# Smaller groups of homes towards the end of a graph kernel, and window transposes in another PSUM bank

## The diff under test

The super of homes 20 to 23 becomes two pairs, and the pair 32, 33 two single homes: 15 supers, 231 tiles. The window's transposes go to `ps_A`, and the count matrices of the tile two after the super's last wait for the window to be added; the sums no longer do. Stores of a group's count matrices go by the tiles of its last super.

```diff
-SUPERS = [tuple(range(4 * s, 4 * s + 4)) for s in range(6)] + [(i, i + 1) for i in range(24, 34, 2)] + [(34,), (35,)]
+SUPERS = [tuple(range(4 * s, 4 * s + 4)) for s in range(5)] + [(i, i + 1) for i in range(20, 32, 2)] + [(i,) for i in range(32, 36)]
...
-assert STORED == 6 and all(len(SUPERS[s]) == UNITS for s in range(STORED))
...
+PIECES = [(g, at, FIRST_OF[SUPERS_OF[g][-1]] + (at + PIECE - 1) * len(SUPERS[SUPERS_OF[g][-1]]) // UNITS)
+          for g in range(STORED) for at in range(0, NB, PIECE)]
...
-            last = stored * PIECE + PIECE - 1
-            if last + AHEAD <= k and last < STORED * NB:
-                group, at = last // NB, last % NB - PIECE + 1
+            if stored < len(PIECES) and PIECES[stored][2] + AHEAD <= k:
+                group, at, last = PIECES[stored]
...
-                        made = ps_src[0:HW, :].rearrange("f (d c m) -> f d c m", d=2, c=2)[:, :, c0, :]
+                        made = ps_A[0:HW, :].rearrange("f (d c m) -> f d c m", d=2, c=2)[:, :, c0, :]
...
             if k >= 1:
                 pe.wait_ge(s_Ac, k)
+            if k - 2 in LAST_OF:
+                pe.wait_ge(s_wina, LAST_OF.index(k - 2) + 1)
...
             if k >= 1:
                 pe.wait_ge(s_acc, k)
-            if k == FIRST_OF[s] and s:
-                pe.wait_ge(s_wina, s)
...
         def turn_window(s):
             pe.wait_ge(s_winc, s + 1)
-            pe.wait_ge(s_acc, LAST_OF[s] + 1)
+            pe.wait_ge(s_Ac, min(NT, LAST_OF[s] + 2))
             for c in range(len(SUPERS[s])):
-                last = nc.tensor.transpose(ps_src[0:HW, c * P:(c + 1) * P], win_copy[:, c, :], ident[:, :])
+                last = nc.tensor.transpose(ps_A[0:HW, c * P:(c + 1) * P], win_copy[:, c, :], ident[:, :])
             last.then_inc(s_winn, 1)
```

More of the change, by code:

```diff
@@ L514, in sync_program @@
                 stored += 1
-        assert stored == STORED * NB // PIECE
+        assert stored == len(PIECES)
         for r in range(KEPT):
@@ L995, in add_window @@
                         to = hid_win[0:HW, i0 * HOME:i0 * HOME + 4 * HOME].rearrange("f (c m) -> f c m", c=2)[:, :, 0:P]
-                        made = ps_src[0:HW, :].rearrange("f (d c m) -> f d c m", d=2, c=2)[:, :, c0, :]
+                        made = ps_A[0:HW, :].rearrange("f (d c m) -> f d c m", d=2, c=2)[:, :, c0, :]
                     else:
                         to = hid_win[0:HW, i0 * HOME:i0 * HOME + P]
-                        made = ps_src[0:HW, c0 * P:(c0 + 1) * P]
+                        made = ps_A[0:HW, c0 * P:(c0 + 1) * P]
                     if odd:
```

## The program it belongs to

```python
flow_fwd = concatenate([x[dst], x[src], edge_attr])     # 32 + 32 + 16 columns
flow_bwd = concatenate([x[src], x[dst], edge_attr])
h = relu(flow @ Wf1 + bf1) @ Wf2 + bf2                  # 64, 64
flow_total = segment_sum(h, concatenate([dst, src]))
x = layernorm(x + relu(flow_total @ Wn1 + bn1) @ Wn2 + bn2)
neigh_mean = segment_sum(x[src], dst) / max(count, 1)
x = layernorm(x + relu(concatenate([x, neigh_mean]) @ W + b))
```

## Where the time went without the edit

| | before |
|---|---|
| median of 3 runs | 1274.64 us |
| profiled execution | 1276.09 us, span 1273.1 us |
| TensorE busy | 1026.3 us, 81% of the span |
| VectorE busy | 968.2 us, 76% |
| GpSimd busy | 831.0 us, 65% |
| granted TensorE clock, mean | 0.887 |
| share of the chain that ended last | GpSimd 62%, issue 20%, TensorE 12% |
| tiles | 229 in 13 supers |

### Profiler output for the unedited kernel

One profiled execution on the slowest core, in us unless ns is written; L12 is line 12 of the kernel. 1 busy time (PEld: TensorE's weight loads), 2 busy tenths in 40 slices (PEclk: granted clock), 3 DMA queues, 4 the chain that ended last, 5 costly groups with the idle time before them and its releaser, 6 DMA issues.

```text
span 1273.1 us, 45100 instructions
## 1 busy us (share of the span) xinstructions
PE 1026.3 (81%) x18475; PEld 965.8 (76%) x18475; DVE 968.2 (76%) x3462; ACT 574.4 (45%) x1030; POOL 831.0 (65%) x817
## 2 busy tenths in 40 slices
PE   4585619997868987888679877999988998988896
PEld 3473419997868977888679877999988998986555
DVE  7688868977766886697568667988998987886614
ACT  2540005564534544555346544665655665664110
POOL 2777777777777777777777777777777777400000
PEclk9556659998988998899789988999999999999597
DMA  5371012203211321322033103231211111102270
GB/s 207 105 268 30 21 28 76 67 20 96 71 36 49 82 52 35 81 61 62 14 83 79 42 15 88 65 79 47 48 37 37 36 23 40 26 14 116 123 238 16
DMA packets 129229, 86.28 MB, mean 68 GB/s; under 512 B 57108, under 2 KB 126203, under 8 KB 128632
## 3 DMA queue, kind: packets, MB, share of 16 engines
q1 hardware_dynamic: 101916, 69.51, 18.6%
q0 software_dynamic: 25792, 13.26, 4.6%
q10 hardware_dynamic: 1308, 0.55, 0.2%
HBM read 39.42 MB, written 43.82 MB: 65 GB/s over the span
## 4 chain that ended last, share of the span: by engine, by line
POOL 62%; issue 20%; PE 12%; DVE 4%; DMA 1%; ACT 1%; POOLq 0%; DVEq 0%; SPq 0%; ACTq 0%
POOL placed L556 62%; PE bank L1356 3%; PE bank L1257 1%; PE bank L1261 1%; PE bank L1259 1%; PE bank L1340 1%; PE bank L1331 1%; PE bank L1286 1%; PE bank L1238 1%; PE bank L1292 1%; DVE hot L953 1%; DMA place_list<-place_i 0%; PE bank L1400 0%; PE bank L1270 0%; ACT hid L657 0%
## 5 line engine op out<-in xcount | busy, mean ns | idle before, releaser
L556 POOL DMA_INDIRECT placed<-rows,places x797 | 817.0, 1025 | 260.8 <-issue 242.5
L953 DVE TENSOR_SCALAR hot<-number,tile 128x128 bf16<-128x128 uint16 x1800 | 352.5, 271 | 41.5 <-DMA tile<-placed 41.5
L647 ACT ACTIVATE hotT<-bank 128x1024 bf16<-128x1024 bf16 (+2 forms) x229 | 231.5, 1011 | 265.7 <-PE bank L1238 262.7
L1257 PE MATMUL bank<-V,hotT 128*128 128x128 bf16 x2700 | 305.4, 223 | 0.0
L1259 PE MATMUL bank<-U,hotT 128*128 128x128 bf16 x2700 | 304.1, 222 | 0.0
L1261 PE MATMUL bank<-Cw,rowT 128*128 128x128 bf16 x2700 | 303.1, 222 | 0.0
L962 DVE SCALAR_TENSOR_TENSOR hid_rest<-bank,hid 128x512 f32<-128x512 f32 (+2 forms) x229 | 155.7, 680 | 109.2 <-ACT hid L657 103.6
L657 ACT ACTIVATE hid<-bank 128x512 bf16<-128x512 f32 (+2 forms) x229 | 136.0, 594 | 224.9 <-PE bank L1261 212.5
L1286 PE MATMUL bank<-hid,hot 128*128 128x64 bf16 (+1 forms) x2700 | 121.1, 195 | 123.0 <-DVE hid L976 108.9
L1286 PEld LDWEIGHTS bank<-hid,hot 128*128 128x128 bf16 x2700 | 99.9, 99 | 128.3 <-DVE hid L976 113.3
L1257 PEld LDWEIGHTS bank<-V,hotT 128*128 128x128 bf16 x2700 | 195.1, 100 | 0.3
(11 more groups left out here) (210 smaller groups left out, 979.4 us busy)
## 6 DMA issues: line engine op xcount, KB each, us to landing
blocks_out<-A SPq DMA_DIRECT2D x30, 490.0 KB
A<-blocks_out SPq DMA_DIRECT2D x6, 2450.0 KB, 14.8
placed<-fill SPq DMA_DIRECT2D x9, 1600.0 KB, 12.8
tile<-placed SPq DMA_DIRECT2D x222, 64.0 KB
placed<-rows,places POOLq DMA_INDIRECT x797
ea_in<-in_edge_attr_dram SPq DMA_DIRECT2D x19, 184.0 KB
ea_in<-in_edge_attr_dram SPq DMA_DIRECT2D x11, 176.0 KB
ea_in<-in_edge_attr_dram SPq DMA_DIRECT2D x3, 192.0 KB
```

The lines of the kernel that those rows point to most:

```text
L556: pool.indirect_dma_start(out=placed, in_=rows[:, m % RR, c, :], in_offset=None, out_offset=bass.IndirectOffsetOnAxis(ap=index, axis=0)).t ...
L647: nc.scalar.activation(hotT[:, k % 2, 0:2 * n * P], ps_hotT[k % 2][:, 0:2 * n * P], ACT.Copy).then_inc(s_hotTc, 1)
L953: ins = v.tensor_scalar(hot[:, k % RH, side, c, :], number[:, at:at + P], who, None, ALU.is_equal)
L1257: nc.tensor.matmul(to, hotT[:, k % 2, c * P:(c + 1) * P], V[:, j, t, :], start=c == 0 and t == 0, stop=False)
```

## Forecast, written ahead of the run

GpSimd's row scatter and the tile pipeline were taken to bound the second stage in turn. Gate -5, extra tile and window +2, bank -5 sum to about -8 us: 1266 us predicted, range 1257 to 1274.

## On the chip

The edit hardly moved the run time (-0.41%).

The change takes 1267.53 us (median of 12 runs, 1262.86 to 1274.06) against 1273.43 us before (12 runs): ratio 0.9959, 95% interval 0.9940 to 0.9977. The profiled executions went from a span of 1273.1 us to one of 1265.1 us.

A forecast was written before the change was run, and what follows sets the result against it.

The forecast's parts named there:

- the extra tile and window: Homes 32 and 33 as single homes: one more tile of one cell in each and one more window, costing 1 to 3 us.
- the gate moves to homes 30 and 31: Last scatter release that can bind: homes 30 and 31 (732 chunks), 58.5 us earlier, so tiles from about 1003.5 us.
- the split of homes 20 to 23 only serves to be at the gate in time: Homes 20 to 23 in pairs feed the pipeline earlier, so it is at the gate in time; the gate stays put.
- The gate's term: Before the last 27 tiles, at the release of homes 32 and 33: the wait of some 5 us goes.
- The bank's term: Window transposes and next sums wait less: about 2.5 us a boundary, half counted over four tail boundaries, 5 us saved.
- its strongest way to the other side: Count matrices' new window wait costs 2 us more at each of five boundaries: about 1279 us; chance of slower 0.10.

## Afterwards

### Why the prediction was right, and which of its terms were not

**Main cause.** The gain is that of the regrouping, by way of the gate between GpSimd's scatter and the tiles (the last release of rows that a tile waits for). In the kernel before, the tiles of homes 32 and 33 could be read only at 1057 us, and VectorE waited 4.7 us for the first. After, the last wait is for homes 30 and 31 at 998 us, 1.4 us long, and the window of these two homes is copied 12.2 us earlier (1072.8 to 1060.6 us): 8.8 us because the pipeline no longer waits around homes 20 to 23 and is further on when it comes to the gate, 3.4 because the wait at homes 32 and 33 is gone. With the new groups and the old bank the kernel took 0.9963 of the time before, as the full change does (0.9959); with the new bank and the old groups 1.0009.

**That the sum met the time is in part luck.** Predicted were -5 us at the gate, +2 for the extra tile and window and -5 for the bank, -8 in all. The profiled executions have -8.0 (the medians -5.9), but from -12.2 us up to the copy of homes 30 and 31, +1.8 over the last four homes and +2.4 in the third stage, for which the sum had no term, and the bank brought no net gain that the intervals show.

**That the gate moves to homes 30 and 31** was right: predicted tiles from about 1003.5 us, the trace has the first one landed at 1001.9.

**That the split of homes 20 to 23 only serves to be at the gate in time** was right, and it carries more than the text gave it. Without it, with the last four homes single, the kernel took 1.0040: the pipeline, which before had waited 8.1 us for the first tile of homes 20 to 23 and 10.4 us for row buffers around it, came 18 us later to the end of homes 28 and 29 in that kernel's profiled execution (a long one, 1285.23 us against a median of 1279.58), and no release held it up behind homes 20 to 23. Without the split of homes 32 and 33, but with that of homes 20 to 23, it took 0.9988: early, it waited 11.3 us at two gates. Each split alone (both measured with the new bank) gives nothing that can be told from no change, or costs 0.4%; the second costs 3.8 us of its own and pays only where the first has brought the pipeline up to it.

**The gate's term, -5 us, was too small; the trace has -12.2.** The prediction priced the 13 tiles of homes 30 and 31 at 53 us, from a mean of 4.07 us over the last 27 tiles that included the filling of the pipeline before the first of them and its emptying after the last. They took 48.1 us between the window copies, 3.70 us a tile. The rest is the first tile, which landed 1.6 us before the time predicted.

**The extra tile and window, 1 to 3 us,** measured 3.8 us for the pair against two single homes with the same bank, 1.8 us net over the last four homes.

**The bank's term, -5 us, failed.** The prediction read 16.0 and 13.2 us of waits at the window's transposes and the next source sums, and counted half as saved at four boundaries (ends of groups). They were joined and hardly shortened: TensorE now waits 31.6 us for the window's add, where the old bank with the new groups has 34.5, because VectorE does not come to that add sooner. At boundaries where VectorE builds a batch of rows first, two waits of up to 1.7 us became one of 2.2 to 3.2, and a pair took 51.4 to 51.6 us with the bank alone where it took 49.5 to 49.8. The prediction had this as its strongest way to the other side (the new wait costing more than the two old ones, 2 us at each boundary); before the gate a loss of that size is what happened, 1.8 us. (Five such boundaries with its own -5 for the gate and +2 for the tile and window make 1281.6 us, not the 1279 it gives.) It cost little because most of those boundaries lie ahead of the gate. Behind it, where VectorE builds nothing more, the bank gives 0.7 us a home: a single home takes 24.9 us with it and 25.6 without. The loss ahead of the gate and the gain behind it together come to nothing that the intervals show.

That VectorE's order is the cause of the wait was shown by turning it: with the window added ahead of the batch and the one-hots, the wait fell from 31.6 to 0.2 us and the kernel took 0.9900 of the time before.

**Most of the slower boundary is the clock.** Behind a wait of 3.18 us eight transposes took 1.04 us in place of 0.61 and twelve matmuls 0.85 in place of 0.52, and the granted clock was 0.50, the lower of its two levels (1.2 in place of 2.4 GHz), from 915.2 to 918.2 us. Behind each of the two shorter waits of the kernel before the same work ran at a granted clock of 1.00. At the boundary at 762 us, where the joined wait was 3.06 us, the clock stayed at 1.00 and the pair took 50.2 us, as with the old bank (50.1); where it fell, pairs took 51.2 to 51.6 us. With the new bank and homes 20 to 23 as one group, two kernels that are alike up to there waited 3.04 and 3.03 us at the boundary ahead of that group; it took 93.3 us where the clock stayed at 1.00 (93.4 before the change) and 95.9 where it fell to 0.50 for some 6 us. The Trainium skill's page TensorE: Matmul & The Clock Gate tells in its section HAM oscillation — how this bites in real kernels that waits (there for DMA) between groups of matmuls let the clock fall so that the next group starts cold. The trace agrees where the clock fell, with a granted clock of 0.50 and 1.04 against 0.61 us.

**The third stage** took 2.4 us longer in the profiled execution (105.6 to 108.0 us from the last window copy). The first 150 neighbour products took 29.14 us in place of 28.27, 0.9 us of it. The wider matrices of the new groups do not explain that: with the old groups, whose matrices are those of before, and the new bank they took 29.02. The last 75 products took 13.03 us in place of 12.61, 0.4 us of it, in every run with homes 20 to 23 in pairs, and 12.61 with the quad kept; there the wider matrices fit. The rest stays open: that stage took 106.7 to 107.9 us in the other variants, 107.0 with the old groups.

### What to carry to other kernels

Where one engine releases work for a pipeline in steps, write down for each step when it is released and when the pipeline gets there; a finer step pays only where the pipeline arrives first, and a cheaper tile only behind the last step at which it waits. The Trainium skill's page Perfetto Trace Analysis, section Optimization Strategy, says: "Sometimes, kernels have multiple regimes, where the most-contended engine changes over time." The trace shows such a change in the chain and not in busy time: the chain is mostly GpSimd's to 998 us and the tile pipeline's from there, while from 700 to 990 us TensorE was busy 265.5 us and GpSimd 223.0. When a wait is to be moved away, look in the timeline at what the engine that ends it is doing; if it does the same work in the same order, the wait will turn up at the next reader, and moving that work as well was worth more here (0.9959 to 0.9900 of the time before) than moving the reader (0.9963 to 0.9959).

### What was not expected of the hardware

Two waits of TensorE of 1.47 and 1.61 us, 2.7 us apart, left the pace of the matmuls as it was, at a granted clock of 1.00; one of 3.18 us was followed by 3 us at 0.50, in which the same work ran at about 0.6 of its pace. So two waits joined into one cost more than their sum there. The length of the wait alone does not tell it: at the same boundary of two kernels alike up to there the clock stayed at 1.00 behind a wait of 3.04 us and fell to 0.50 behind one of 3.03, and in the kernel after it fell behind one of 2.74 us and stayed behind one of 3.06.

The runs of the kernel after spread over 11 us (1262.86 to 1274.06), those of before, measured beside them, over 4 us; the variant with the window added first over 3 us (1259.92 to 1262.99, 4 runs). What spreads them was not tried.
